# Decoder layer with routed experts: expert 0's gate product ahead of the last spread, a quantised copy behind three gates, and unread products of half the size

### What is the reference?

```python
xq = _ste(xn, _act_quant(xn))                 # bit_linear: the quantised output of cross attention
return jnp.einsum('bni,oi->bno', xq, wq)
...
shared_out = _swiglu(x, shared_gate, shared_up, shared_down)
logits = x @ gate_w.T
top_id = jnp.argmax(logits, axis=-1)
score = jax.nn.sigmoid(jnp.max(logits, axis=-1))
xs = x * score[:, None]
def body(acc, ws):
    wg, wu, wd, e = ws
    xe = jnp.where((top_id == e)[:, None], xs, 0.0)
    return (acc + _swiglu(xe, wg, wu, wd), None)
```

### What was edited?

ScalarE's copy of the transposed quantised output moves from ahead of the four gates of group 0 to behind the third of them. Expert 0's gate product moves from behind the four spreads to between the third and the last; it needs S[0] read once by VectorE, so the last spread goes to S[1] and waits for VectorE's second product, and the up product waits for the fourth. The move is in the function that all batches share. The unread products have 256 columns in place of 512, and their counts go from 2, 1, 5, 6 and 1 to 4, 2, 9, 11 and 2.

```diff
--- before.py
+++ after.py
@@ -64,8 +64,8 @@
 WINDOW = {0: {}, 1: {3: 0}, 2: {0: 1, 2: 2, 3: 3}, 3: {0: 4, 2: 5, 3: 6}}
 HIDDEN = {0: {}, 1: {2: 0}, 2: {0: 1, 1: 2, 2: 3}, 3: {0: 4, 1: 5, 2: 6}}
 AHEAD = 3
-STEADY_SCORES = {(0, 3): 2, (1, 3): 1}
-TAIL_GAP, ROUTE_GAP, SPREAD_GAP = 5, 6, 1
+STEADY_SCORES = {(0, 3): 4, (1, 3): 2}
+TAIL_GAP, ROUTE_GAP, SPREAD_GAP = 9, 11, 2
 NAT_AT = {5: 0, 7: 1}
 QB = 64
 HEAD = 5 * BR * QB
@@ -685,14 +685,14 @@
                     for u in range(GZ * g, GZ * g + GZ):
                         softplus(u)
                     act.preload_act_table_set("silu_and_others")
-                    if b >= 3 and g == 0:
-                        tail(b - 3, 6)
                     for n in range(4):
 
                         h = 4 * g + n
                         act.wait_ge(sem["masked"], at("masked", b, h + 1))
                         v = PRB[:, head_at(h) % 8, :]
                         act.activation(v, v, ACT.Silu, scale=GATE).then_inc(sem["gated"], 1)
+                        if b >= 3 and g == 0 and n == 2:
+                            tail(b - 3, 6)
                         if b >= 3 and n in WINDOW[g]:
                             gate(b - 3, WINDOW[g][n])
                     if b >= 3 and g == 0:
@@ -916,7 +916,7 @@
             def keep_busy(n, bank):
 
                 for _ in range(n):
-                    pe.matmul(bank, WKA[:], WQA[:], start=True, stop=True)
+                    pe.matmul(bank[:, 0:T], WKA[:], WQA[:, 0:T], start=True, stop=True)
 
             def attention1(b):
                 pe.wait_ge(sem["kstack"], at("kstack", b, PER["kstack"]))
@@ -995,7 +995,6 @@
                         if b >= 3 and g == 1:
                             keep_busy(SPREAD_GAP, S[0])
                             spread_inputs(b - 3)
-                            gate_product(b - 3, 0)
                             up_product(b - 3, 0)
                         if g:
                             for j in range(3):
@@ -1080,11 +1079,12 @@
                     pe.wait_ge(sem["ln3_var"], at("ln3_var", B - 2, 1))
                 for k in range(4):
                     if k == 3:
-                        pe.wait_ge(sem["xe"], at("xe", b, 1))
+                        gate_product(b, 0)
+                        pe.wait_ge(sem["xe"], at("xe", b, 2))
                     for e in (2 * k, 2 * k + 1):
                         for t in range(TH):
                             c = T * (e % 2) + P * t
-                            last = pe.matmul((S[0], S[1], MISC, S[0])[k][:, c:c + P],
+                            last = pe.matmul((S[0], S[1], MISC, S[1])[k][:, c:c + P],
                                              CR[:, t, e:e + 1].to_broadcast([P, P]), identF[:], start=True, stop=True)
                     last.then_inc(sem["bc"], 1)
 
@@ -1099,16 +1099,19 @@
                 if e:
                     pe.wait_ge(sem["silu"], at("silu", b, e))
                 else:
-                    pe.wait_ge(sem["xe"], at("xe", b, 4))
+                    pe.wait_ge(sem["xe"], at("xe", b, 1))
                 product(b, e, FG, S[0], "g")
 
             def up_product(b, e):
                 if e:
                     pe.wait_ge(sem["hT"], at("hT", b, e))
+                else:
+                    pe.wait_ge(sem["xe"], at("xe", b, 4))
                 product(b, e, FU, S[1], "up")
 
             def gate_up(b, e):
-                gate_product(b, e)
+                if e:
+                    gate_product(b, e)
                 up_product(b, e)
                 if e:
                     down(b, e - 1)
@@ -1665,7 +1668,7 @@
                 for k in range(4):
                     dve.wait_ge(sem["bc"], at("bc", b, k + 1))
                     dve.tensor_tensor(XE[:, 2 * k:2 * k + 2, :],
-                                      (S[0], S[1], MISC, S[0])[k][:].rearrange("p (e t) -> p e t", e=2),
+                                      (S[0], S[1], MISC, S[1])[k][:].rearrange("p (e t) -> p e t", e=2),
                                       X2T[:].unsqueeze(1).to_broadcast([P, 2, T]), ALU.mult).then_inc(sem["xe"], 1)
 
             def hidden(b, e):
```

### What does the profiler show before the change?

How to read it: one execution, slowest core, us unless ns; L and a number is a source line. 1 busy time by engine, 2 the same in 40 slices (tenths; PEclk the granted TensorE clock), 3 DMA queues, 4 the chain that set the end, 5 groups by cost and what they waited for, 6 DMA issues and landing times. The chain is left out here.

```text
span 1733.1 us, 23959 instructions
## 1 busy us (share of the span) xinstructions
PE 1344.5 (78%) x9011; PEld 594.2 (34%) x9011; DVE 1217.0 (70%) x2230; ACT 970.9 (56%) x1505; POOL 491.0 (28%) x574
## 2 busy tenths in 40 slices
PE   3275477568888988889889988898889882787878
PEld 1023223113324542255225522462246220116157
DVE  4274287967787788798879887888878782673133
ACT  0370661065677646774777467746775672572831
POOL 6153441342404313251323242514053101000000
PEclk9966556555999899999999999999999895799999
DMA  5101200120012001200120011101120001000000
GB/s 170 58 1 35 93 15 5 74 65 1 24 58 63 1 9 68 60 13 1 63 61 24 1 49 51 49 1 35 51 60 2 8 11 40 1 1 5 1 1 7
DMA packets 35412, 57.88 MB, mean 33 GB/s; under 512 B 2984, under 2 KB 27056, under 8 KB 33376
## 3 DMA queue, kind: packets, MB, share of 16 engines
q1 hardware_dynamic: 35296, 56.35, 10.1%
HBM read 42.78 MB, written 13.57 MB: 33 GB/s over the span
## 5 line engine op out<-in xcount | busy, mean ns | idle before, releaser
L754 ACT ACTIVATE PRB<-SS 128x512 f32<-128x512 f32 (+1 forms) x728 | 398.3, 596 | 210.4 <-PE SS L1158 210.0
L1600 DVE TENSOR_REDUCE PRB<-ZP 128x2 f32<-128x802 f32 x296 | 292.4, 988 | 98.0 <-PE ZP L1142 97.5
L1516 DVE SCALAR_TENSOR_TENSOR PRB<-PRB,SINKS 128x320 f32<-128x320 f32 x512 | 283.6, 621 | 85.5 <-ACT PRB L695 85.2
L1158 PE MATMUL SS<-QS,KS 64*128 64x512 bf16 x780 | 237.2, 400 | 92.0 <-ACT PRB L754 52.0
L552 POOL TENSOR_SCALAR_AFFINE_SELECT PRB<-PRB 64x512 f32<-64x512 f32 x256 | 189.4, 740 | 198.5 <-ACT PRB L680 183.2
L1600 DVE TENSOR_REDUCE PRB<-ZMA 128x2 f32<-128x802 f32 x216 | 213.4, 988 | 41.8 <-PE ZMA L1142 41.1
L1171 PE MATMUL ZMA<-PRB,V 128*9 128x512 f32 (+1 forms) x1664 | 225.4, 618 | 0.7 <-ACT PRB L746 0.6
L680 ACT ACTIVATE PRB<-ZP 128x512 f32<-128x512 f32 x216 | 123.0, 615 | 63.7 <-PE ZP L935 62.2
L695 ACT ACTIVATE PRB<-PRB 128x1280 f32<-128x1280 f32 x128 | 154.3, 1261 | 2.6 <-POOL PRB L552 2.3
L1158 PEld LDWEIGHTS SS<-QS,KS 64*128 64x128 f16 x780 | 61.1, 96 | 264.4 <-ACT PRB L754 196.5
L935 PE MATMUL ZP<-QS,KS 64*64 64x256 bf16 (+1 forms) x592 | 100.0, 330 | 62.3 <-ACT PRB L680 31.0
(11 more groups left out here) (242 smaller groups left out, 1865.2 us busy)
## 6 DMA issues: line engine op xcount, KB each, us to landing
QS<-q_scr SPq DMA_DIRECT2D x32, 384.0 KB
CIN<-in_ctx_t SPq DMA_DIRECT2D x8, 768.0 KB
q_scr<-PRB SPq DMA_DIRECT2D x8, 768.0 KB, 3.5
KS<-k_scr SPq DMA_DIRECT2D x16, 312.0 KB
k_scr<-KT SPq DMA_DIRECT2D x8, 416.0 KB, 4.5
KS<-k_scr SPq DMA_DIRECT2D x16, 208.0 KB
KS<-k_scr SPq DMA_DIRECT2D x32, 96.0 KB
KS<-k_scr SPq DMA_DIRECT2D x16, 104.0 KB
```

Of the source, the lines that this page charges most:

```text
L754: act.activation(PR2[0:n, u % 8, :], S[u % 2][0:n, :], ACT.Exp).then_inc(sem["sexp"], 1)
L1158: pe.matmul(bank[0:n, :], KS2[half(kv % 2), b % 2, kv // 2, n4 * P:n4 * P + n], QS2[half(kv % 2), b % 2, kv // 2, :, :].rearrange("p g t - ...
L1516: ins = dve.scalar_tensor_tensor(out=v, in0=v, scalar=SINKS[:, NH * br + h:NH * br + h + 1], in1=v, op0=ALU.is_ge, op1=ALU.mult)
L1600: dve.tensor_reduce(out=MPAIR.rearrange("p t (r x) c -> p t r x c", r=2)[:, t, :, 2 * n + g, c], in_=bank2[:, :, 0:MCOLS], axis=AX.X, op=A ...
```

### How long did it take before?

| | |
|---|---|
| median of 3 runs | 1749.19 us (1747.82 to 1755.32) |
| profiled execution, its own time | 1734.92 us |
| span of its profile | 1733.1 us |
| PE (TensorE) busy | 1344.5 us, 78% |
| DVE (VectorE) busy | 1217.0 us, 70% |
| ACT (ScalarE) busy | 970.9 us, 56% |
| POOL (GpSimd) busy | 491.0 us, 28% |
| mean granted TensorE clock | 0.877 |

### Faster or slower?

Change in run time: +1.7%.

The changed kernel took 1774.64 us (1774.15 to 1775.74 in 4 runs) against 1748.51 us of the kernel before (1736.22 to 1755.32 in 4 runs): 1.0168 times, 95% interval 1.0127 to 1.0209. It became slower by about 26 us, where 1751 us was forecast. The profiled execution has a span of 1772.4 us, at a mean granted TensorE clock of 0.866 (before: 1733.1 us, 0.877).

A forecast was written before the change was run, and what follows sets the result against it. The prediction took five of eight batches as bound by a chain across engines with gaps filled by unread products, not one engine's load. Five times (-0.3 + 0.7) gave +2 us: 1751 us, range 1742 to 1758.

The forecast's parts named there:

- The moved gate product: Between third and last spread: fourth product and twelve VectorE thresholds start 1 us later, partly regained; costs 0.5 to 1 us a batch.
- The unread products: Eleven halves replacing six whole ones end the second gap about 0.4 us sooner; about -0.3 us a batch in all.
- The end of the first gap: Where unread products precede the transposes of the quantised output: claimed hidden behind ScalarE's copy; no size of its own.
- The copy behind three gates: Gates 0 to 2 run in ScalarE's idle time before the quantised copy, which starts 0.1 us later; gain none, about +0.1 us.
- After the last batch: The same gate product move behind the last batch: about 0.
- the way named as strongest against the forecast: Waits swallow the late thresholds; each batch keeps 1 to 2 us from earlier gates and shorter gaps: 1741 us; faster 0.16.
- Slower: The outcome of a slower kernel, chance 0.14, beside 0.70 for within 0.5% and 0.16 for faster.

### Why was the prediction wrong?

The main cause: the moved gate product makes VectorE's thresholds and its copy of the values late, TensorE waits 1.19 us in place of 0.32 us for that copy at the start of the attention's third group of heads, and its granted clock then falls to 1.2 GHz for part of the group. In the changed kernel that group takes 22.4 us at a mean clock of 0.77 in place of 17.1 us at 1.00. It was as long or longer in all five batches in which the experts of an earlier batch run beside the attention, where the kernel before had one long group (22.9 us) in five. The move alone took 1778.40 us against 1738.54 us (1.0238 times, 1.0209 to 1.0267). With the same move and one unread product put into that wait, which leaves VectorE as late as the move makes it, the kernel took 1745.45 us, and the group 18.0 us at full clock. So of the 5.3 us that a third group lost, about 0.9 us (18.0 less 17.1) is the late hand-over and its knock-on, and about 4.4 us (22.4 less 18.0) is TensorE at half its clock.

This accounts for a part of the loss only. In the profiled executions the stretch with these five batches took 783.6 us at a mean clock of 0.97 before and 824.5 us at 0.92 in the changed kernel, and 22 of these 41 us stand in the third groups. With the gate product moved alone it took 827.0 us at 0.92, and with the unread product in the wait 795.4 us at 0.97; 21 of these 32 us stand in the third groups. The rest goes with a lower clock in other stages, and what sets it there stays open.

Point by point:

- The moved gate product, forecast at 0.5 to 1 us a batch. This step failed. What it does was seen rightly: the last spread and VectorE's thresholds start about 1 us later (VectorE waited 0.92 us for the spread against 0.20 us). Its direct price fits too, 0.9 us in the third group. But the forecast took the rest of the chain to run at the speed of the rows before, and so left out that TensorE's clock falls behind the longer wait. In place of 1 us, the move cost (1778.40 - 1738.54) / 5, about 8 us a batch.
- The unread products, forecast at -0.3 us a batch. The stretch behind ScalarE's copy of the quantised output, up to the copy of the transposed input X2T, did become shorter, from 6.19 us (728.07 to 734.26) to 5.78 us (729.65 to 735.43), as the sum had it. As a whole the step missed in sign: alone, the halved products took 1.0055 times (1.0027 to 1.0083), and with equal columns in every place 1.0056 times (1.0032 to 1.0080). The end of the first gap (the unread products ahead of the transposes of the quantised output) was forecast as hidden behind the copy, and was not. In the trace before, the transposes for which the copy waits started at 727.76 us, as this gap ended, though their input was ready at 727.17 us. In the changed kernel the gap's 18 instructions took 5.53 us, partly at the low clock, against 4.56 us, and the copy waited for them.
- The copy behind three gates, forecast at none to +0.1 us, which the sum left out. That it gains nothing agrees with the runs: both moves with whole products took 1777.43 us, the gate product alone 1778.40 us, and their intervals overlap. Its start was forecast 0.1 us later. In the changed kernel it came 1.2 us later behind the batch's first softplus (11.3 in place of 10.1 us), where TensorE's first gap ran partly at the low clock; in the one batch of both moves with whole products whose first gap ran at full clock, it came 0.2 us later.
- After the last batch, forecast at about 0. No run isolates that stretch. From the last softplus to the end the traces have 414.0 us before, 415.3 us in the changed kernel and 412.3 us with the gate product moved alone, so no cost shows.
- The chances: the way named as strongest against the forecast was a gain, 1741 us. Slower had a chance of 0.14, but a loss by the clock was not among the ways considered, although the trace before had a batch with it: its fourth batch took 22.9 us in the third group, at 0.70.

The Trainium skill, in "TensorE: Matmul & The Clock Gate", section "A second HAM failure mode: psum-queue depth-cycling", tells of a kernel that cycles through PSUM banks and whose TensorE paused briefly between groups of matmuls often enough for its clock to swing between half and full rate. This case agrees in kind: with the gate product moved alone, waits of 0.72 and 1.19 us stand at the start of the third group, and the matmuls from about 769 us on take about twice as long (2.08 us against 1.13 us for a gate product).

What stays open: a low clock at the first gap is seen with halved and with whole products, in all five batches of the changed kernel, in two of five with the unread product in the wait and in none of the kernel before, and no run tells what sets it. Nor is the clock of the third group a function of the one wait alone. With two of the twelve thresholds run in VectorE's wait the kernel took 1747.89 us, and the wait ahead of the transposes was 0.26 us in all five batches of its trace; the third group had 1.00 in two of them and 0.70 in three. With the halved products alone the wait was 0.32 to 0.33 us, and three of five third groups were long. The extra 3.2 us behind the third group in the fifth batch of the changed kernel, at 0.96 in place of 0.99, was read from the trace and not tried by itself.

### What carries over to other kernels?

A microsecond of delay on another engine can cost several on TensorE, when it lengthens a wait after which TensorE's clock falls: read the granted clock of each stage beside its length, and look whether the kernel before already loses it in some repetitions, as this one did in one batch of five. When a filled gap moves, find where the wait went that the old order did not have, and put the unread work there. Price a reorder on all engines that wait for its results, and give a loss by the clock its own place among the outcomes.

### What was not expected of the hardware?

One unread product of two instructions (1.12 us) in a wait of 1.19 us took 4.4 us off a group of 22.4 us and, with what came back in other stages, some 33 us off the kernel (1778.40 to 1745.45 us, with 1738.54 and 1739.35 us for the kernel before beside them). And the same program order with the same 0.26 us wait gave a third group at clock 1.00 in one batch and at 0.70 in the next.
